# Per-head attention: row maxima carried as two extra rows of the stacked queries, with a lag of 15 units

### What does this kernel compute?

```python
# L0_xattn: windowed cross attention, h = 16 heads, dk = 16, W = 64
scores = jnp.einsum('bhnqd,bhnkd->bhnqk', qb, kband) * math.sqrt(dk)
valid = (rel >= -W) & (rel <= W) & (kpos >= 0) & (kpos < s)
scores = jnp.where(valid[None, None], scores, neg)
attn = jax.nn.softmax(scores, axis=-1)
out = jnp.einsum('bhnqk,bhnkd->bhnqd', attn, vband)
...
# L0_ffn: two chosen experts, each an encoder layer with 16 heads, hd = 16
scores = jnp.einsum('bhqd,bhkd->bhqk', q, k) / scale
attn = jax.nn.softmax(scores, axis=-1)
o = jnp.einsum('bhqk,bhkd->bhqd', attn, v).transpose(0, 2, 1, 3).reshape(b, s, d)
```

### What does the change do?

Two free rows of each head's stack (rows 48 and 49 of the 64) take over the maxima. The keys' stack holds 1.0 there, by a bias in the ScalarE copy that builds it; the queries' stack holds the high and the low part of the negated maximum, written by two SyncE transfers for every eight units out of `maxT`, which now has 16 rows. The matmul with `pick_head` is gone, and the first scores read 48 rows instead of 64. The turn of the maxima and the copy to `maxT` come one unit earlier, the transposed scores two units later.

```diff
-LAG = 13
+LAG = 15
+STACK = 3 * HD
...
             def scores(n, qt):
...
-                                 stacked_q[r:r + 64, g, s * SEQ + qt * P:s * SEQ + (qt + 1) * P],
-                                 stacked_k[r:r + 64, g, s * SEQ:(s + 1) * SEQ], start=(mask is None),
+                                 stacked_q[r:r + STACK, g, s * SEQ + qt * P:s * SEQ + (qt + 1) * P],
+                                 stacked_k[r:r + STACK, g, s * SEQ:(s + 1) * SEQ], start=(mask is None),
...
             def open_scores_t(n):
...
                 if n % BATCH_UNITS == 0:
-                    pe.wait_ge(*a["maxT"](it, n // BATCH_UNITS + 1))
+                    pe.wait_ge(*a["maxrow"](it, 32 * (n // BATCH_UNITS + 1)))
...
-                pe.matmul(PS[:, bank, :].rearrange("p (k q) -> p k q", k=2), pick_head[:, n % BATCH_UNITS, :],
-                          maxT[:, slot, :].unsqueeze(1).to_broadcast([P, 2, SEQ]), start=(mask is None), stop=False)
...
             def turn_max(b):
                 pe.wait_ge(*a["maxsplit"](it, b + 1))
                 for qt in range(2):
-                    last = pe.transpose(PS[:, 7, qt * P:(qt + 1) * P], max_split[:, qt, :].bitcast(F32), identity[:, :])
+                    last = pe.transpose(PS[0:2 * BATCH_UNITS, 7, qt * P:(qt + 1) * P],
+                                        max_split[:, qt, :, :, :].rearrange("p j w g -> p (j w g)").bitcast(F32), identity[:, :])
...
-                if n % BATCH_UNITS == 1 and 1 < n < UNITS:
+                if n % BATCH_UNITS == 0 and 1 < n < UNITS:
                     turn_max(n // BATCH_UNITS - 1)
                 if t >= 0:
-                    if n == UNITS + 2:
+                    if n == UNITS:
                         turn_max(BATCHES - 1)
...
-                act.activation(dst[:, n // 2, :], PS[:, stack_bank(n), :], ACT.Copy).then_inc(a[done].sem, 1)
+                if n % 2:
+                    act.activation(dst[:, n // 2, :], PS[:, stack_bank(n), :], ACT.Identity, bias=ones_rows[:, :])\
+                        .then_inc(a[done].sem, 1)
+                else:
+                    act.activation(dst[:, n // 2, :], PS[:, stack_bank(n), :], ACT.Copy).then_inc(a[done].sem, 1)
...
             def copy_max(b):
                 dve.wait_ge(*a["maxturned"](it, b + 1))
-                if b >= 2:
-                    dve.wait_ge(*a["scoresT"](it, (b - 1) * BATCH_UNITS))
-                dve.tensor_copy(maxT[:, b % 2, :], PS[:, 7, 0:SEQ]).then_inc(a["maxT"].sem, 1)
+                if b:
+                    dve.wait_ge(*a["maxrow"](it, 32 * b))
+                dve.tensor_copy(maxT[:, b % 2, :], PS[0:2 * BATCH_UNITS, 7, 0:SEQ]).then_inc(a["maxT"].sem, 1)
...
+        def sp_max_rows(sp, it, a):
+
+            half = BATCH_UNITS // 2
+            for b in range(BATCHES):
+                sp.wait_ge(*a["maxT"](it, b + 1))
+                s, g = b * BATCH_UNITS // HEADS, b * half % BLOCKS
+                for j in range(2):
+                    row = 64 * j + STACK
+                    sp.dma_start(stacked_q[row:row + 2, g:g + half, s * SEQ:(s + 1) * SEQ].bitcast(F32),
+                                 maxT[j * BATCH_UNITS:(j + 1) * BATCH_UNITS, b % 2, :].bitcast(F32))\
+                        .then_inc(a["maxrow"].sem, 16)
...
@@ sp_phase1, each iteration
                 sp_load1(sp, it + 1)
+                sp_max_rows(sp, it, att1)
                 sp_store1(sp, it)
...
@@ sp_phase2, each iteration
                 expert = sp_experts(sp, it + 1)
+                sp_max_rows(sp, it, att2)
                 sp.wait_ge(*two["y"](it, 1))
```

More of the change, by code:

```diff
@@ L110, in build @@
         stack_k = sba("stack_k", [P, 2, 4, P], F32R)
-        pick_head = sba("pick_head", [P, BATCH_UNITS, P], F32R)
+        ones_rows = sba("ones_rows", [P, 1])
         V1 = sba("V1", [P, TILES, HEADS, 32])
@@ L114, in build @@
         neg_max = sba("neg_max", [P, 2, HEADS])
-        max_split = sba("max_split", [P, 2, P], F32R)
-        maxT = sba("maxT", [P, 2, SEQ], F32R)
+        max_split = sba("max_split", [P, 2, 2, 2, BATCH_UNITS // 2], F32R)
+        maxT = sba("maxT", [2 * BATCH_UNITS, 2, SEQ], F32R)
         outT = sba("outT", [P, 4, SEQ])
@@ L145, in attention_signals @@
                     (("input", 1), ("V1", 1), ("high", KT), ("low", KT), ("stacked", 2 * BLOCKS), ("q", BLOCKS), ("k", BLOCKS),
-                     ("scores", UNITS), ("max", UNITS), ("maxsplit", BATCHES), ("maxturned", BATCHES), ("maxT", BATCHES),
+                     ("scores", UNITS), ("max", UNITS), ("maxsplit", BATCHES), ("maxturned", BATCHES), ("maxT", BATCHES), ("maxrow", 32 * BATCHES),
                      ("scoresT", UNITS), ("exp", UNITS), ("pv", QUADS), ("outT", 2), ("outturned", 2), ("normed", 2),
@@ L187, in open_scores_t @@
             def open_scores_t(n):
-                bank, slot = 2 + n % 2, n // BATCH_UNITS % 2
+                bank = 2 + n % 2
                 if n % BATCH_UNITS == 0:
-                    pe.wait_ge(*a["maxT"](it, n // BATCH_UNITS + 1))
+                    pe.wait_ge(*a["maxrow"](it, 32 * (n // BATCH_UNITS + 1)))
                 if n >= 2:
@@ L204, in scores_t @@
                                  stacked_k[r:r + 64, g, s * SEQ + kt * P:s * SEQ + (kt + 1) * P],
-                                 stacked_q[r:r + 64, g, s * SEQ:(s + 1) * SEQ], start=False, stop=(kt == 1))
+                                 stacked_q[r:r + 64, g, s * SEQ:(s + 1) * SEQ], start=(mask is None),
+                                 stop=(mask is None or kt == 1))
                 if kt == 1:
@@ L336, in dve_attention @@
                     dve.wait_ge(*a["max"](it, n + 1))
[L337 to L343, removed]
+                    raw = neg_max[:, :, h + 1 - BATCH_UNITS:h + 1].rearrange("p q (g j) -> p q j g", j=2)
+                    high, low = max_split[:, :, :, 0, :], max_split[:, :, :, 1, :]
+                    link(dve, dve_chain, dve.tensor_copy(high, raw))
+                    dve.tensor_tensor(low, raw, high.bitcast(F32), ALU.subtract).then_inc(a["maxsplit"].sem, 1)
+                if n % BATCH_UNITS == 0 and b > 0:
                     copy_max(b - 1)
@@ L468, in build @@
                       (cosT, "cosT"), (sinT, "sinT"), (stack_stage[0], "stack_q"), (stack_stage[1], "stack_k"),
-                      (qk[:, 0:2, :], "pick_head"),
+                      (ones_rows, "ones_rows"),
                       (block_diag, "block_diag"), (identity, "identity"),
@@ L501, in sp_phase1 @@
                 sp_load1(sp, it + 1)
+                sp_max_rows(sp, it, att1)
                 sp_store1(sp, it)
+            sp_max_rows(sp, PAIRS - 1, att1)
             sp_store1(sp, PAIRS - 1)
@@ L699, in dve_phase1 @@
                 dve.tensor_copy(dst[:, :, :, :], stack_stage[n])
-            dve.tensor_copy(pick_head[:, :, :].rearrange("p h k -> p (h k)"),
-                            qk[:, 0:2, :].rearrange("p t f -> p (t f)"))
-            dve.memset(max_split[:, :, :].bitcast(F32), 0.0)
             dve.memset(logits8[:, :, :], FAR)
@@ L930, in sp_phase2 @@
                 sp_store2(sp, it)
+            sp_max_rows(sp, BATCH - 1, att2)
             sp_store2(sp, BATCH - 1)
@@ L1886, in more_layout @@
         h[n] = np.stack(v)
+    h["ones_rows"] = np.zeros((P, 1), np.float32)
+    for first in range(0, P, 64):
+        h["ones_rows"][first + STACK:first + STACK + 2] = 1.0
     h["aw"] = _rows(f["L1_attn_W_qkv"])
```

### What did one profiled run look like?

How to read it: one execution, slowest core, us unless ns; L and a number is a source line. 1 busy time by engine, 2 the same in 40 slices (tenths; PEclk the granted TensorE clock), 3 DMA queues, 4 the chain that set the end, 5 groups by cost and what they waited for, 6 DMA issues and landing times.

```text
span 5087.3 us, 65631 instructions
## 1 busy us (share of the span) xinstructions
PE 4352.3 (86%) x23112; PEld 3217.4 (63%) x23168; DVE 2520.8 (50%) x5668; ACT 1600.9 (31%) x2811; POOL 643.3 (13%) x534
## 2 busy tenths in 40 slices
PE   6788778887799999989999996777776999999995
PEld 4554555455466666666666664555555888888885
DVE  4444544445345455444555453444445555555556
ACT  2332323332333343333344331222222333333331
POOL 0000000000000000000000000000001333333332
PEclk8888888898889999999999996666666999999998
DMA  1000000000112221122221121100103000000000
GB/s 67 9 21 12 21 21 8 21 12 9 77 73 98 90 101 72 72 89 84 88 101 72 72 73 34 45 30 25 46 26 92 13 12 12 10 12 12 12 9 34
DMA packets 98406, 227.27 MB, mean 45 GB/s; under 512 B 15402, under 2 KB 61354, under 8 KB 90162
## 3 DMA queue, kind: packets, MB, share of 16 engines
q1 hardware_dynamic: 98354, 226.57, 12.7%
HBM read 196.63 MB, written 29.92 MB: 45 GB/s over the span
## 4 chain that ended last, share of the span: by engine, by line
issue 68%; PE 22%; POOL 3%; DMA 3%; DVE 1%; SPq 1%; POOLq 0%; ACT 0%; DVEq 0%; ACTq 0%
PE PS L1700 15%; PE PS L1711 8%; DMA x<-scratch_x 3%; POOL rstd L391 1%; POOL xb L1124 1%; POOL hvar L1615 1%; POOL xb L1116 0%; POOL xb L861 0%; SPq L897 0%; SPq L496 0%; DVE rr L1099 0%; DVE rr L1102 0%; DVE xn L384 0%; DVE xn L1069 0%; DVE xn L1070 0%
## 5 line engine op out<-in xcount | busy, mean ns | idle before, releaser
L331 DVE TENSOR_REDUCE neg_max<-PS 128x2 f32<-128x512 f32 x768 | 522.6, 691 | 357.1 <-PE PS L180 349.0
L295 ACT ACTIVATE prob<-PS 128x512 f32<-128x512 f32 x768 | 459.3, 598 | 602.2 <-PE PS L203 602.0
L391 POOL TENSOR_TENSOR rstd<-var_eps,minus_half 128x2 f32<-128x2 f32 (+1 forms) x136 | 103.8, 763 | 2984.3 <-DVE var_eps L380 2984.3
L1782 DVE SCALAR_TENSOR_TENSOR acc<-PS,route,acc 128x256 f32<-128x256 f32 x1088 | 451.3, 477 | 52.3 <-PE PS L1711 47.4
L1700 PE MATMUL PS<-x_high,w_high 128*128 128x512 f32 x1088 | 427.6, 393 | 27.7 <-DVEq L1801 27.7
L1823 POOL TENSOR_TENSOR h_low<-hidden_t,h_high 128x512 fp32r<-128x512 f32 x272 | 352.6, 1296 | 736.3 <-ACT h_high L1748 736.3
L1700 PE MATMUL PS<-x_low,w_high 128*128 128x512 f32 x1088 | 427.3, 393 | 0.0
L1700 PE MATMUL PS<-x_high,w_low 128*128 128x512 f32 x1088 | 423.9, 390 | 0.0
L196 PE MATMUL PS<-maxT,pick_head 128*128 128x512 f32 x768 | 421.1, 548 | 2.6
L1773 DVE TENSOR_TENSOR hidden_t<-silu_g,PS 128x512 f32<-128x512 f32 x272 | 187.3, 689 | 434.7 <-ACT silu_g L1746 434.7
L203 PE MATMUL PS<-stacked_q,stacked_k 64*128 64x256 f32 x1536 | 400.2, 342 | 0.0
(11 more groups left out here) (315 smaller groups left out, 7903.1 us busy)
## 6 DMA issues: line engine op xcount, KB each, us to landing
w_down<-in_f_down SPq DMA_DIRECT2D x32, 1408.0 KB, 9.6
w_up<-in_f_up SPq DMA_DIRECT2D x32, 1028.0 KB, 6.7
w_qkv<-in_f_qkv SPq DMA_DIRECT2D x32, 898.0 KB, 5.9
w_out<-in_f_out SPq DMA_DIRECT2D x32, 640.0 KB, 4.8
w_expert<-in_experts SPq DMA_DIRECT2D x34, 384.0 KB, 3.0
cT<-in_ctxT SPq DMA_DIRECT2D x16, 512.0 KB, 4.9
scratch_x<-y SPq DMA_DIRECT2D x16, 512.0 KB, 2.9
xT<-in_xT SPq DMA_DIRECT2D x8, 512.0 KB, 4.1
```

Of the source, the lines that this page charges most:

```text
L295: act.activation(prob[:, n % PROBS, :, :].rearrange("p k q -> p (k q)"), PS[:, 2 + n % 2, :], ACT.Exp)\
L331: dve.tensor_reduce(neg_max[:, :, h], PS[:, h % 2, :].rearrange("p (q k) -> p q k", q=2), AX.X, ALU.max, negate=True).then_inc(a["max"].se ...
L1782: last = dve.scalar_tensor_tensor(out=acc[:, tile, :], in0=PS[:, 4 + 2 * (n % 2) + t // 2, (t % 2) * DIM:(t % 2 + 1) * DIM], scalar=route4 ...
```

### What were the times without the change?

| | before |
|---|---|
| time, median of 3 runs | 5086.26 us (5083.31 to 5089.66) |
| profiled execution, its own time | 5089.15 us |
| its span | 5087.3 us |
| mean granted TensorE clock | 0.888 |
| PE busy | 4352.3 us (86%) |
| DVE busy | 2520.8 us (50%) |
| ACT busy | 1600.9 us (31%) |
| first and last maximum-spreading matmul start | 123.2 and 3025.7 us |

### What happened to the run time?

Slower: a run takes 1.0% more time than it did.

The changed kernel takes 5140.56 us (median of 4 runs, 5135.6 to 5148.55) against 5087.96 us (4 runs, 5083.31 to 5091.41): ratio 1.0105, 95% interval 1.0088 to 1.0123. It is slower by about 53 us; a gain of 118 us was forecast.

What follows compares the result with a forecast made beforehand. TensorE was taken to bound each attention's middle, with VectorE capping unmasked gains. Phase 1 gains of 5.7 us eight times (46) and phase 2 gains sixteen times (72) sum to 118 us: 4970 us, range 4915 to 5035.

Steps and rivals of the forecast that it cites:

- TensorE sets the pace: Middle of each attention: TensorE bounds a full unit, 1.20 us masked and 0.86 unmasked, against 0.69 for VectorE's maximum.
- the removed matmul: 768 maximum-spreading matmuls, 0.55 us mean but overlapping: each takes 0.22 us from TensorE at full clock, nearly twice at half.
- VectorE then caps the gain: Unmasked units: VectorE keeps a unit from going below about 0.75 us.
- The masked half: Masked units: from 1.20 to 1.0 us in the middle, and 0.2 us gained by each unit at the end.
- The unmasked gain: Unmasked units: from 0.86 to 0.76 us in the middle, 0.12 us gained by each unit at the end.
- The stretches at half clock: Phase 2 attentions: about 1.7 us more gain each for the stretches at half clock, sixteen times.
- The lag costs about 0.7 us an attention: Lag of 15: two full units become two of scores alone and two of transposed scores alone, costing about 0.7 us.
- The transfers are hidden: Copy of the maxima to their use: about 4.2 us available, copy and landing need 3.3 us.
- The strongest way to the other side: 48-row scores not beside 64-row, 0.21 us per middle unit; transfers 2 us late; lag: about 5100 us; slower outcome 0.08.

### Why was the prediction wrong?

The main cause: in the unmasked phase (the expert layers, 16 iterations) TensorE's granted clock fell from 0.96 to 0.81 of 2.4 GHz, and that phase took 84 us more, while the masked phase gained 38 us. That the loss comes through the clock is shown by iterations with the same matmuls in one run: with the lag of 15 alone an unmasked iteration took 107.1 us at 0.98 and 119.5 us at 0.86; the change with a lag of 13 took 103.8 us at 0.90 and 116.3 us at 0.75. That is 12 to 13 us of an iteration for 0.12 to 0.15 of clock. And in a stretch at 2.4 GHz the change with the lag of 13 did 16 unmasked units in 13.8 us, the kernel before in 18.4 us: away from the clock it gains.

Point by point:

- *TensorE sets the pace, and the removed matmul is worth about 0.2 us a masked unit and 0.10 to 0.12 an unmasked one, since VectorE then caps the gain.* The masked half is right where the clock held: a unit fell from 1.20 to 0.97 us (forecast 1.0). The masked phase gained 38 us where 46 were forecast. At about the same clock an iteration of it fell from 160.4 to 153.6 us (0.88 and 0.90), but in four of eight the clock stayed low for longer in the end stretch, and a whole such iteration took 160.4 us at 0.84, as long as before. The unmasked gain was put too small: at 2.4 GHz it was 0.29 us a unit (the 18.4 and 13.8 us above, with the lag of 13), to 0.86 us with the product with V included. The forecast took 0.86 us as the time of a unit before from two units without that product; with it the kernel before took 1.15 us, so VectorE's 0.69 us was not near.
- *The stretches at half clock stay and only add 1.7 us of gain an attention.* This is the step that failed. The sum took the granted clock of before as given and counted its half-clock stretches as a bonus. The runs show that the clock changes with the schedule. In a typical unmasked iteration the stretch in which both kinds of scores run gained 3.5 us (2.8 of them units that the lag moved elsewhere), but the stretch of transposed scores alone took 23.8 us at 0.57 instead of 17.7 us at 1.00, where the lag alone makes it 20.2 us at 1.00, and the rest of the layer took 2.7 us more.
- *The lag costs about 0.7 us an attention.* It costs 1.2 us in an unmasked attention at nearly the full clock, and nothing in the masked phase, but with the lag alone changed the kernel lost 3.3% (ratio 1.0328), since the clock of the unmasked phase went to 0.86. No sum of unit times shows that.
- *Two causes, not additive.* The lag alone costs 3.3%, everything but the lag costs 0.6% (the change with a lag of 13, ratio 1.0057), and both together 1.1%. With the lag of 15 the rest of the change is a gain, 5253 us to 5141 us; with the lag of 13 it is a loss.
- *The transfers are hidden.* Right as far as the trace shows: 4.4 us from the copy of the maxima to their use (forecast 4.2), and what TensorE waited for there was a maximum.
- *The strongest way to the other side, 48-row matmuls that no longer run beside 64-row ones, and late transfers.* Neither happened. The two kinds start at the same time in the trace, and with 64 rows put back the kernel took 5145.3 us. That rival would have given about 5100 us, by mechanisms that were absent, so its being nearer is luck; no rival of the prediction had the clock.

How much the clock took can only be estimated. With 12.5 us for 0.15 of clock, as between the two iterations at a lag of 13, the 0.15 lost in the unmasked phase is worth some 200 us over 16 iterations; with 7.2 us for 0.10, as between two iterations of the changed kernel itself (110.7 us at 0.85, 117.9 us at 0.75), some 170 us. That would put the changed kernel at 4940 to 4970 us at the old clock. By the other way, 32 units of 0.29 us less 1.2 us for the lag, 16 times, and the 38 us of the masked phase, it comes to about 4920 us. No run had the changed kernel at that clock, so none of this is shown.

What makes the clock fall is only partly settled. Filling TensorE's pauses in the unmasked phase of the kernel before took its clock to 1.00 and the time to 0.9925 of it, so pauses matter there. The Trainium skill, in "TensorE: Matmul & The Clock Gate", section "The HAM clock gate (the "warmup" mystery)", calls the throttled clock the default that activity lifts; that run agrees. Two others don't follow from pauses alone. In the changed kernel with filled pauses TensorE was busy 24.5 of 25.0 us in its middle stretch, mostly at 1.2 GHz. With the lag of 15 alone, and so with the full-height matmul still in each unit, it was busy 21.23 of 21.3 us there at 0.77, and its waits for exponentials ahead of the product with V came to no more than in the kernel before (10.5 and 13.0 us over the whole unmasked phase). With a full-height 512-column matmul in each unit, filled pauses and the lag of 13 the clock of the phase was 0.95; with the same matmul, the lag of 15 and unfilled pauses 0.84. These two differ in more than one thing, and the first was no faster than the changed kernel (5136.7 us), in part since its masked phase took 1343 us against 1317. Two rivals were not tested: a pause of 0.6 to 0.8 us for a maximum, shortly before the two kinds of scores run together, which no run filled, and the transfers that write the maxima during the attention. The latter can't be the only cause, since the lag alone lowered the clock without them. Why the clock fell early in the attention in 7 of 16 iterations of the same instructions and not in the others stays open.

### What carries over to other kernels?

Before you take matmuls off TensorE in a loop whose clock is granted in full, ask what keeps it granted: read the granted clock of each stretch, and write a rival in which it falls there. Time a unit over a stretch that holds all of its work, not between two neighbours that happen to leave a part out. Compare iterations of identical instructions at different clocks in one trace; that prices the clock without a further run, for the place where it falls in them. A change of lag that added 1.2 us an iteration by itself cost 12 us more through the clock, so try parts of a change one by one and together.

### What did the runs show of the hardware that was not expected?

- More work made the kernel faster: 352 matmuls whose results nobody reads, all in phase 2, took it from 5087.53 to 5048.18 us (ratio 0.9925), with the clock of that phase at 1.00 instead of 0.96.
- TensorE can be busy nearly all the time and be at 1.2 GHz: busy 24.5 of 25.0 us at a mean granted clock of 0.56, and 21.23 of 21.3 us at 0.77 in the kernel with only the lag changed.
- The clock falls into a pattern: with the lag of 15 alone twelve iterations in a row took 119.4 to 119.5 us, each with its falls in the same places, after a first one of 107.1 us and two of 122.2 and 120.8 us.
